# Moving work within the steps of a fused LayerNorm, Mamba2 and mixture-of-experts kernel: the first steps, the row ends and one weight split

## The edit

1. **Start.** SyncE loads head and wdt directly behind the four x tiles; bcpar, par and row 1's x are issued behind the second B/C weight. ScalarE's wait for the four constants becomes a wait for head and wdt, and a wait for bcpar and par stands at B/C step 0. ScalarE rounds the first B/C weight before its x_high copies. GpSimd's first `split_bc` also waits for all four normalisations. VectorE's `constants` goes behind the four `normalise`. TensorE waits for wdt only in project_dt, and issues four matmuls of `ones` with `ident4` (128x512, float32) into bank_d first.
2. **dt.** a_t is made by ScalarE (an activation Copy with a scale per partition) in place of VectorE.
3. **Steps.** `normalise` and `add_bias` stand directly behind yg. At a row's first full step (tb.n == 0) ScalarE copies the gate before y_split. project_input waits for `sgate` itself; y_diag waits for x_dt itself.
4. **Row ends.** In steps without ta TensorE runs y_diag before project_input, and norm_columns 0 and 2 before project_state; columns 2 go through bank_c and columns 3 through bank_a (before: the other way). ScalarE's x_high(0) goes between x_dec and x_dt. The base weight is rounded one step later, after x_high(1); its low half is made by VectorE in one instruction at the end of the last step, in place of GpSimd's two.
5. **Tail.** ScalarE's copy of the transposed expert weights is cut into four of 128 columns; each expert product waits for its own.

```diff
 @block.sync
-            sp.dma_start(par[:], par_d).then_inc(s["consts_in"], 16)
-            sp.dma_start(bcpar[:], bcpar_d).then_inc(s["consts_in"], 16)
-            sp.dma_start(head[:], head_d).then_inc(s["consts_in"], 16)
-            sp.dma_start(wdt_raw, wdt_d).then_inc(s["consts_in"], 16)
-            sp.dma_start(xacc[:, 1], x_d[1].rearrange("t p d -> p t d")).then_inc(s["x_in1"], 16)
+            sp.dma_start(head[:], head_d).then_inc(s["head_in"], 16)
+            sp.dma_start(wdt_raw, wdt_d).then_inc(s["head_in"], 16)
...
+                    if b == 0 and j == -1:
+                        sp.dma_start(bcpar[:], bcpar_d).then_inc(s["consts_in"], 16)
+                        sp.dma_start(par[:], par_d).then_inc(s["consts_in"], 16)
+                        sp.dma_start(xacc[:, 1], x_d[1].rearrange("t p d -> p t d")).then_inc(s["x_in1"], 16)
 @block.gpsimd
+                        if b == 0 and g is None:
+                            pool.wait_ge(s["ln_xn"], NT)
...
-                    if tb and not ta and b + 1 == NB:
-                        pool.wait_ge(s["f_whi"], 1)
-                        k = slice(0, 2) if tx else slice(2, KC)
-                        v.tensor_tensor(w_base_lo[:, k], w_base[:, k], w_base_hi[:, k].bitcast(F32),
-                                        ALU.subtract).then_inc(s["f_wlo"], 1)
 @block.scalar
-            act.wait_ge(s["consts_in"], 64)
+            act.wait_ge(s["head_in"], 32)
...
+            round_bc(0, 0, 0)
             for t in range(NT):
                 x_high(0, t)
...
 def dt_tables():
+                    act.wait_ge(s["dt_v"], b * 10 + 9)
+                    v.activation(a_t[:], dt_t[:], ACT.Copy, scale=a_neg[:, 0:1]).then_inc(s["dt_a"], 1)
...
+                    if b == 0 and j == 0:
+                        act.wait_ge(s["consts_in"], 32)
...
 def step(tq, tp, ta, tx, tb, tc):
-                    if tx and not ta and tb and b + 1 == NB:
-                        act.wait_ge(s["base_in"], 16)
-                        done(act, "gate_pe", tx.i)
-                        v.activation(w_base_hi, w_base, ACT.Copy).then_inc(s["f_whi"], 1)
...
                         by_head(x_dec, decay, tx, NS).then_inc(s["x_dec_done"], 1)
-                        by_head(x_dt, dt_tok, tx, NT).then_inc(s["x_dt_done"], 1)
                     if tb and not ta:
                         for t in (0,) if tx else range(1, NT):
                             x_high(b + 1, t)
...
+                            if b + 1 == NB and t == 1:
+                                act.wait_ge(s["base_in"], 16)
+                                done(act, "gate_pe", tb.i)
+                                v.activation(w_base_hi, w_base, ACT.Copy).then_inc(s["f_whi"], 1)
+                    if tx:
+                        by_head(x_dt, dt_tok, tx, NT).then_inc(s["x_dt_done"], 1)
...
                         done(act, "y_gated", tb.i)
+                        if tb.n == 0:
+                            gate_copy(ta)
                         v.activation(y_split[:, tb.q, 0], yg[:], ACT.Copy,
...
-                v.activation(hw_t[row][:], acc[1][:], ACT.Copy).then_inc(s["f_ht"], 1)
+                for t in range(NT):
+                    tok = slice(t * P, (t + 1) * P)
+                    v.activation(hw_t[row][:, tok], acc[1][:, tok], ACT.Copy).then_inc(s["f_ht"], 1)
 @block.vector
             norm_scale(0)
-            constants()
             for t in range(NT):
                 normalise(0, 0, t)
+            constants()
...
-                v.tensor_scalar(a_t[:], dt_t[:], a_neg[:, 0:1], None, ALU.mult).then_inc(s["dt_v"], 1)
...
                         v.tensor_tensor(yg[:], y1[:], sg[:, tb.q, :], ALU.mult).then_inc(s["y_gated"], 1)
+                    if tb and 25 <= tb.n < 25 + NT:
+                        normalise(b + 1, (NB - 1) - b, tb.n - 25)
+                    if tb and 30 <= tb.n < 30 + NT and b + 1 == NB:
+                        dve.wait_ge(s["bias_in"], 16)
+                        add_bias(0, tb.n - 30)
...
                         if not tx:
                             x_low(b + 1, 3)
+                        if not tx and b + 1 == NB:
+                            dve.wait_ge(s["f_whi"], 1)
+                            v.tensor_tensor(w_base_lo, w_base, w_base_hi.bitcast(F32), ALU.subtract)\
+                                .then_inc(s["f_wlo"], 1)
                     if conv:
                         fall_off(ta, 1)
-                    if tb and 25 <= tb.n < 25 + NT:
-                        normalise(b + 1, (NB - 1) - b, tb.n - 25)
-                    if tb and 30 <= tb.n < 30 + NT and b + 1 == NB:
-                        dve.wait_ge(s["bias_in"], 16)
-                        add_bias(0, tb.n - 30)
 @block.tensor
             pe.wait_ge(s["consts_ready"], 1)
-            pe.wait_ge(s["wdt_ready"], 4)
+            for _ in range(4):
+                v.matmul(bank_d[:], ones[:], ident4[:], start=True, stop=True)
...
 def project_input(tb):
+                    if tb.n < NTILE - 1:
+                        done(pe, "sgate", tb.i + 1)
...
 def step(tq, tp, ta, tx, tb, tc):
                     if tb:
-                        if tx:
-                            done(pe, "sgate", tx.i)
...
-                        project_input(tb)
-                        y_diag(tb)
+                        if ta:
+                            project_input(tb)
+                            y_diag(tb)
+                        else:
+                            y_diag(tb)
+                            project_input(tb)
...
-                    if tb:
-                        project_state(tb)
                     if tb and not ta:
                         if tx:
                             done(pe, "conv", tx.i, 3)
                             norm_columns(b + 1, 0)
                         else:
-                            done(pe, "ln_lo", (b + 1) * NT + 1)
-                            if b + 1 == NB:
-                                pe.wait_ge(s["f_xt"], 2)
+                            done(pe, "state_first", tb.i)
                             norm_columns(b + 1, 2)
-                            norm_columns(b + 1, 3)
+                    if tb:
+                        project_state(tb)
+                    if tb and not tx:
+                        done(pe, "ln_lo", (b + 1) * NT + 1)
+                        if b + 1 == NB:
+                            pe.wait_ge(s["f_xt"], 2)
+                        norm_columns(b + 1, 3)
```

More of the change, by code:

```diff
@@ L229, in norm_bank @@
         def norm_bank(m, t):
-            return acc[t] if m == 0 else (bank_a, bank_a, bank_a, bank_c)[t]
+            return acc[t] if m == 0 else (bank_a, bank_a, bank_c, bank_a)[t]
         block = ctx.enter_context(nc.Block())
@@ L493, in bc @@
                                          scale=hp[:, TAP3:TAP3 + 1], bias=hp[:, BIAS:BIAS + 1]).then_inc(s["bc_u0"], 1)
-                    if gp is not None and not (b and j < 0):
+                    if gp is not None and not (b and j < 0 or j == -2):
                         round_bc(b, gp, half)
@@ L530, in first_tap, with gate_copy @@
                                  bias=hp[:, BIAS:BIAS + 1]).then_inc(s["u0"], 1)
+                def gate_copy(ta):
+                    done(act, "gate_pe", ta.i)
+                    v.activation(sg[:, ta.q, :], bank_c[:], ACT.Silu).then_inc(s["sgate"], 1)
                 def by_head(out, table, tile, n):
@@ L599, in step @@
                         x_full(0, 3)
-                    if ta:
-                        done(act, "gate_pe", ta.i)
-                        v.activation(sg[:, ta.q, :], bank_c[:], ACT.Silu).then_inc(s["sgate"], 1)
+                    if ta and not (tb and tb.n == 0):
+                        gate_copy(ta)
                     if tq and tq.n >= 2:
@@ L629, in constants @@
             def constants():
-                dve.wait_ge(s["consts_in"], 64)
                 dve.wait_ge(s["wdt_ready"], 2)
@@ L704, in chain @@
                     ins.then_inc(s["dt_v"], 1)
-                    dve.wait_ge(s["dt_v"], b * 11 + k)
+                    dve.wait_ge(s["dt_v"], b * 10 + k)
                 z, up, ln = fall[:, 0], fall[:, 1], x_dt[:].rearrange("p c l -> p (c l)")
@@ L991, in project_dt @@
             def project_dt(m):
+                pe.wait_ge(s["wdt_ready"], 4)
                 pe.wait_ge(s["ln_hi"], (m + 1) * NT)
@@ L1025, in dt_transposes @@
                 def dt_transposes():
-                    pe.wait_ge(s["dt_v"], b * 11 + 9)
+                    pe.wait_ge(s["dt_v"], b * 10 + 9)
                     transposes(dt_t[:], acc[1]).then_inc(s["dt_tr"], 1)
-                    pe.wait_ge(s["dt_v"], b * 11 + 10)
+                    pe.wait_ge(s["dt_a"], b + 1)
                     transposes(a_t[:], acc[0]).then_inc(s["dt_tr"], 1)
@@ L1051, in bc @@
                             if j == 0 and k == 1:
-                                pe.wait_ge(s["dt_v"], b * 11 + 1)
+                                pe.wait_ge(s["dt_v"], b * 10 + 1)
```

(8 more changed lines are left out.)

10 lines of the change are left out of this document (5 added, 5 removed).

## What the kernel has to compute

```python
x = x + mamba2(layernorm(x))     # gate, hBC, dt = split(h @ in_proj_w.T); 128 heads of 64, 8 groups, state 128
x = x + moe(layernorm(x))        # x @ W_base.T + b_base + top-2 of 8 LoRA experts (rank 16), router softmax

# mamba2, per head:
hBC = silu(causal_conv4(hBC) + conv_b);  dt = softplus(dt + dt_bias);  A_dt = -exp(A_log) * dt
Y_diag: (C B^T * exp(segsum(A_dt))) @ (hs * dt)      # inside chunks of 128 tokens
states: B^T @ (hs * dt * decay), carried over the 4 chunks;  Y_off = C @ state * exp(cumsum)
y = Y_diag + Y_off + D * hs;  xg = y * silu(gate)
out = rmsnorm_per_group(xg) * norm_weight @ out_proj_w.T
```

## Baseline

| what | us |
|---|---|
| median of 3 runs | 1652.01 (1651.88 to 1652.06) |
| the profiled execution | 1650.32 |
| its span, first to last instruction | 1648.6 |
| TensorE busy | 1617.4 (98%) |
| VectorE busy | 1407.0 (85%) |
| ScalarE busy | 1092.3 (66%) |
| GpSimd busy | 693.6 (42%) |

### Its profile

The page is one execution under the profiler, slowest core; times in us unless marked ns, Lnnn a source line. Parts: engine busy times, 40 slices in busy tenths (PEclk is TensorE's granted clock), DMA queues, the critical chain, the costliest instruction groups (busy, mean ns, idle before and its releaser), DMA issues.

```text
span 1648.6 us, 29073 instructions
## 1 busy us (share of the span) xinstructions
PE 1617.4 (98%) x9720; PEld 1359.1 (82%) x9720; DVE 1407.0 (85%) x2384; ACT 1092.3 (66%) x2967; POOL 693.6 (42%) x433
## 2 busy tenths in 40 slices
PE   7999999999999999999899999999999999999989
PEld 5888888888888888888788888888888888888876
DVE  6888888889898888888888888888989888888886
ACT  5577666666667676666567766766666666676661
POOL 3354434444344344344334443443544434434440
PEclk9999999999999999999999999999999999999999
DMA  4355445444454454453125544544444444445421
GB/s 142 122 149 146 121 137 147 126 133 135 130 140 136 125 145 120 140 146 116 50 79 170 145 130 130 152 126 134 139 127 139 127 132 143 125 137 144 111 71 51
DMA packets 101556, 210.92 MB, mean 128 GB/s; under 512 B 13600, under 2 KB 30624, under 8 KB 101280
## 3 DMA queue, kind: packets, MB, share of 16 engines
q1 hardware_dynamic: 101408, 209.06, 43.8%
HBM read 205.87 MB, written 3.15 MB: 127 GB/s over the span
## 4 chain that ended last, share of the span: by engine, by line
PE 91%; DVE 5%; issue 2%; ACT 1%; POOL 1%; DMA 0%; SPq 0%; DVEq 0%; POOLq 0%; ACTq 0%
PE bank_a L971 21%; PE bank_c L971 20%; PE bank_d L1099 7%; PE acc L1123 7%; PE acc L1125 7%; PE acc L1124 7%; PE bank_b L1108 5%; PE bank_c L980 4%; PE bank_b L1088 3%; PE acc L971 3%; PE bank_c L1088 2%; PE bank_b L971 1%; DVE fall L799 1%; PE bank_d L1133 1%; DVE state L789 1%
## 5 line engine op out<-in xcount | busy, mean ns | idle before, releaser
L367 POOL TENSOR_TENSOR wlo<-wraw,whi 128x1024 fp32r<-128x1024 f32 x128 | 304.6, 2380 | 774.5 <-PE bank_a L971 750.2
L799 DVE TENSOR_TENSOR_SCAN fall<-fade_row,ident 128x512 f32<-128x512 f32 x256 | 313.3, 1225 | 1.0 <-POOL m_t L342 1.0
L747 DVE SCALAR_TENSOR_TENSOR u<-bank_a,par,u 128x511 f32<-128x511 f32 (+2 forms) x384 | 285.1, 743 | 5.6 <-ACT u L529 5.4
L789 DVE SCALAR_TENSOR_TENSOR state<-state,chunk_decay,bank_b 128x64 f32<-128x64 f32 x512 | 121.0, 278 | 167.9 <-PE bank_b L1088 163.2
L538 ACT ACTIVATE x_dt<-bank_c,dt_tok 128x64 f32<-128x64 f32 x992 | 220.5, 377 | 0.0
L971 PE MATMUL bank_a<-xhi,whi 128*128 128x512 f32 x544 | 213.6, 393 | 0.8 <-POOL wlo L351 0.4
L538 ACT ACTIVATE x_dec<-bank_c,decay 128x64 f32<-128x64 f32 x744 | 165.6, 322 | 72.8 <-PE bank_c L980 72.8
L1123 PE MATMUL acc<-wo_split,y_split 128*128 128x512 f32 x512 | 212.0, 414 | 0.0
L971 PE MATMUL bank_a<-xhi,wlo 128*128 128x512 f32 x544 | 211.8, 389 | 0.0
L971 PE MATMUL bank_a<-xlo,whi 128*128 128x512 f32 x544 | 211.7, 389 | 0.0
L971 PE MATMUL bank_c<-xhi,whi 128*128 128x512 f32 x512 | 202.1, 395 | 0.0
(11 more groups left out here) (240 smaller groups left out, 3248.9 us busy)
## 6 DMA issues: line engine op xcount, KB each, us to landing
wraw<-in_wmain_dram SPq DMA_DIRECT2D x128, 512.0 KB, 4.3
fade_row<-fade_scratch SPq DMA_DIRECT2D x256, 256.0 KB, 4.3
woraw<-in_wo_dram SPq DMA_DIRECT2D x128, 256.0 KB, 3.2
sdo<-exp_acs_scratch SPq DMA_DIRECT2D x256, 96.0 KB, 4.2
wraw<-in_wbc_dram SPq DMA_DIRECT2D x16, 512.0 KB, 3.6
out_dram<-xacc SPq DMA_DIRECT2D x8, 256.0 KB, 2.0
xacc<-in_x_dram SPq DMA_DIRECT2D x4, 256.0 KB, 3.7
xacc<-in_x_dram SPq DMA_DIRECT2D x1, 1024.0 KB, 7.8
```

Source lines behind the costliest of these rows:

```text
L367: v.tensor_tensor(wlo[:, tp.q].rearrange("p a k c -> p (a k c)"), wraw[:, tp.q, :], whi[:, tp.q].rearrange("p a k c -> p (a k c)").bitcast ...
L747: v.scalar_tensor_tensor(out=u[:, lag:T], in0=bank_a[:, 0:T - lag], scalar=hp[:, TAP3 - lag:TAP3 - lag + 1], in1=u[:, lag:T], op0=ALU.mult ...
L799: v.tensor_tensor_scan(fall[:, i], fade_row[:, ta.q, i], ident4[:], 0.0, ALU.mult, ALU.add)\
```

## Expected

TensorE, busy 98% of the span, was taken as the bound, leaving only gaps and low-rate work. Seven terms summed to -10.85 us, from the median 1652.01 to 1641.2; own range 1639.5 to 1642.5, wide range 1638.6 to 1645.

## Timing with the edit

Change in run time: -0.79%.

The changed kernel takes 1638.89 us in the median (1638.6 to 1639.32, 4 runs); the kernel before, beside it, 1651.95 us (1651.68 to 1652.06, 4 runs). The ratio is 0.9921 with a 95% interval of 0.9908 to 0.9934: faster, by 13.06 us. Between the two profiled executions the gain is less, 1650.32 to 1638.6, or 11.7 us. Most of what follows is about the terms of these 11.7 us and about the 1.3 us between the two.

The account below looks back on a forecast made before the run.

Parts of the forecast that it names:

- rivals A to E: Start rate low, 0.13; GpSimd's wlo before wdt_lo, 0.1; row ends gain nothing, 0.14; stalls only move, 0.05; moved instructions collide, 0.02.
- Start, -2.0: Kernel start: four early matmuls raise TensorE's rate and waits go; first main projection at 16.2 instead of 18.28 us.
- rival A: Start: TensorE's rate is low again at the first transposes or never raised; start only -0.7, 1642.5 us; chance 0.13.
- the last x_low bind the dt projection: Start: eight matmuls reach 15.0, TensorE waits for the last x_low at 15.3, four more end at 16.2 us.
- The bound of -0.7: Start without the raised rate: transposes take 3.55 us again, only the 0.40 + 0.25 and 0.1 are gained.
- The idle 1.83 before 820.97 did not lower it: Row 1's dt: a 1.83 us idle left TensorE's rate up, so the start's few idle microseconds should too.
- Normalisation and bias, -5.3: Steps at tiles 25 (both rows) and 33 (row 1): moved behind yg, VectorE avoids GpSimd, three stalls go; -5.3 us.
- First steps, 0: A row's first steps: the sg wait goes, but the carry still binds; 0 us, bounds -0.6 and +0.4.
- Row 0's end, +0.7: Row 0's last two steps: at tile 63 project_input comes behind y_diag's wait for m_t; net +0.7 us.
- a_t, -1.75: Row 1's dt: ScalarE makes a_t, so transposes run at about 819.2 instead of 820.97; -1.75 us.
- Row 1's end, -2.1: Row 1's last steps: base weight's low half leaves GpSimd, yg and m_t come earlier; -2.1 us, bounds +0.7 and -3.
- Tail, -0.4: Tail: copy cut in four, first expert product starts after the first; idle 0.75 becomes about 0.4; -0.4 us.

Follow-up runs that it names:

- no_warm: Changed kernel without the four matmuls that TensorE issues first; 1640.97 us.
- before_again: The kernel before, unedited, run and profiled once more; 1651.78 us, ratio 0.9996.
- a_t_back: Changed kernel with a_t made by VectorE again; 1641.42 us.
- no_pool_wait: Changed kernel without GpSimd's wait for the four normalisations before the first B/C low half; 1642.76 us.
- after_again: The changed kernel, unedited, run once more in a later set; 1638.79 us.
- input_first63: Changed kernel with project_input ahead of y_diag again in tile 63's step alone; 1637.34 us.
- norm_back: Changed kernel with normalise and add_bias again at the end of the step; 1644.76 us, ratio 0.9954.
- gate_back: Changed kernel with the gate copy behind y_split again in a row's first full step; 1639.59 us.
- input_first63_again: Changed kernel with project_input ahead of y_diag in tile 63's step alone, repeated in one set with the unedited changed kernel; 1637.16 us.
- base_back: Changed kernel with the base weight's rounding in tile 62's step and its low half on GpSimd in two instructions again; 1640.78 us.
- input_first_both: Changed kernel with project_input ahead of y_diag again in the steps of tiles 62 and 63; 1636.55 us, ratio 0.9903 to the kernel before.

## Review

### Why the prediction was right, and where it was off

The forecast of 1641.2 lies 2.3 us over the 1638.89 measured. The measured time is inside the wide range, 0.3 above its lower edge, and outside the forecast's own range (1639.5 to 1642.5), 0.6 below it. The mechanisms are those that the prediction names, save that x_low did not set the pace of the start, and none of the rivals A to E came in the two profiles of the changed kernel. Step by step:

- **Start, -2.0; measured -2.67 in the profile, and more in the median.** The level was up at the first transpositions, by no_warm because of the four products. The Trainium skill, "TensorE: Matmul & The Clock Gate", Part 1, has the throttled level as the default that matmul activity releases; the 2.02 us with and the 3.65 us without the four products agree, and by that rule what was left of rival A was the idle time behind them. The transpositions began 0.76 earlier, not a tenth; 0.60 of it is the arrival of x in these two executions, which no edit made, and without that luck the term is -2.07. That this is the forecast's -2.0 is in part luck too. The prediction had the last x_low bind the dt projection; in the profile the four x_low take 2.48, not 2.9, and end at 14.23, before the products that read them begin at 14.69. Against that the transpositions took 2.02 for some 1.7, and the idle time behind them was 0.88 for 0.69. The bound of -0.7 without the raised level did not come out either: like for like, no_warm against before_again, it is 0.14. Last, the prediction took the start of one execution as that of the kernel: before has its dt projection at the lower level in some executions (four products in 2.08 in before_again, 1.20 in the earlier trace rows), and then the first main projection is at 19.8. Against that start the change gains 4.1 us or a little more. This is the likely source of the difference of 13.06 and 11.7; that it is all of it was not shown, as two executions of the kernel before were profiled and some of the others lost the level later on.
- **"The idle 1.83 before 820.97 did not lower it"** was read rightly, but it is no rule: the same 1.83 us lowered the level in a_t_back and in no_pool_wait. The step that gave rival A only 0.13 for a longer idle time leant on it. In the changed kernel the idle time behind the four products was 0.43 us (1.67 in after_again, 2.38 in input_first63), and the level held.
- **Normalisation and bias, -5.3; measured -5.3.** norm_back brings back 5.27 of the 5.31. The Trainium skill, "SBUF — State Buffer", "Who interferes with whom", says that whichever of the two engines starts first keeps the other out for the whole instruction. The 2.52 us normalisation of norm_back, which begins 0.14 behind GpSimd's and ends 0.28 behind it, agrees. It seems to work the other way too: GpSimd's wlo at 380.07, which starts while VectorE's scan runs (379.55 to 380.76), is 2.87 us long instead of 2.38, at no cost. No run isolates that.
- **First steps, 0; measured 0.** gate_back shows it: the wait goes from `sg` to the carry.
- **Row 0's end, +0.7; measured +0.73.** The two joins are in the profile as the prediction put them, and input_first63_again takes back 0.89 of row 0. That the new order costs time in row 0 was foreseen; that it costs in row 1 as well (0.86, and 1.59 with tile 62) was not drawn from it.
- **a_t, -1.75; measured -1.74**, and up to 3.3 where the level would have fallen.
- **Row 1's end, -2.1; measured -2.06.** By base_back 1.9 of it is the base weight. But the number is a sum of a gain and a loss: with project_input ahead of y_diag in both tiles (input_first_both) the same end takes 14.19, 3.65 less than before, which is more than the -3 that the prediction gave as the best case. The low half took 2.78 instead of 2.3, of which the first 0.63 beside GpSimd's sqacc (1590.52, 1.34 long); 0.65 us of wait were left before `ms`, so it cost nothing.
- **Tail, -0.4; measured -0.23.** The first copy of 128 columns releases the product, but the idle time is 0.52, not 0.4; the four copies take 0.79, as expected. No run takes this edit back by itself.

The sum of the measured terms is -11.3 for -10.85, and 0.4 more lies in the stretches between them. The other 1.3 of the 2.3 us is the kernel before, whose profiled execution was faster than its median by more than that of the changed kernel (1.6 for 0.3).

### What to carry to other kernels

Where TensorE is busy 98% of the span, look at each gap for what the late engine did, and move that instruction to a place where GpSimd, which keeps it out, is idle: here 0.5 us of VectorE's work lasted 2.5 in the wrong place, and moving it was free. Keep a product of TensorE ahead of a join (a wait for another engine's result) whose other side is late, and look twice before putting two joins in a row (tile 63: 0.9 us in each row). When several edits go in together, take each back by itself: this change holds one, y_diag ahead of project_input at the row ends, that costs 2.2 us. Before a stall is sized from one profile, profile the kernel twice: a stall of 2 us or a cold start has a second price in TensorE's level, paid in some executions only.

### What the runs showed of the hardware that was not expected

- The granted clock is no witness for the start. It reads 1.00 over the first 10 us in every profile, also from 10 to 18 us of before_again, where four products take 2.08 and 1.91 us, half the rate. Once the products had run at the upper level it did show a fall (0.50 at 818 us of a_t_back, at 14 us of norm_back, at 16 us of no_pool_wait). Before that, the distance between like instructions is what to read.
- An idle time of 1.83 us was followed by the lower level twice and left it alone twice, in four profiles (in no_pool_wait a second one of 0.78 came close behind). Behind the transpositions 2.09 us were followed by the lower level (norm_back), 0.88 us (changed kernel) and 1.22 us (par_first) were not; behind the four products 1.85 us (input_first_both) and 2.38 us (input_first63) were not either. What decides stays open. The last of these is TensorE's row of input_first63:

```profile
10.95 2.03 PE L991 MATMUL acc<-ident,xn 128*128 128x128 f32 x16 [2.38 <-DVE xn L673]
```

- Eight passes of the four products at the start took between 5.10 and 6.47 us in the eleven profiles of kernels that have them. Two such passes take 0.86 start to start in the tail (L1237 of the changed kernel), so eight would take 3.4 at that rate and 6.9 at half of it, an estimate. The level thus seems to rise within them, at a moment that moves; no record shows the rise itself.
